# Filling half of the key slots through DRAM and moving the convolution ahead of the score ring

## The chip, the cores and the metric

One Trainium2 chip, all 8 cores, one program on each. Cores 0 to 3 work on the first sequence, 4 to 7 on the second; within a sequence each core produces 256 of the 1024 rows and no core talks to another. The metric is the device time of the slowest core in microseconds, the median over runs.

## The reference, cut to what matters

Two layers over x of shape (2, 1024, 128). The first is a gated one-head attention with an MLP plus a ternary gated feed-forward net. The second, around which the change lies, adds two attentions of 16 heads of 8 and a mixture of experts:

```
xn = layernorm(x)
# a = 1: attention on a convolved input, bfloat16
xs = conv3(xn); xs = xs + xs @ pe_w.T
q, k, v = split(xs @ qkv_w.T)            # 16 heads of 8, by a plain reshape
A = softmax(q @ k.T / sqrt(8)) @ v @ out_w.T
# a = 0: attention in float32, then 8 experts
q, k, v = xn @ Wq, xn @ Wk, xn @ Wv      # 16 heads of 8
o1 = layernorm(xn + (softmax(q @ k.T / sqrt(8)) @ v) @ Wo + bo)
F = layernorm(o1 + sum over the top two experts of gate * (gelu(o1 @ We1 + be1) @ We2 + be2))
out = x + A + F
```

## The kernel before

**First layer (to about 145 us).** The 1024 rows are two blocks of 512. TensorE runs units in the order of FIRST, EARLY, BESIDE and TAIL (lines 85 to 93); the last is m2 of block 1, the second MLP product, in four quarters of 128 rows (`last`, L839). Just ahead of it `normed_turned(0)` (L1003) turns the normalised block 0. VectorE adds each quarter of m2 to x in `last_rows` (L485) and normalises in `layer1_norm` (L496), for block 0 with roots from GpSimd's `inverse_root`.

**Splitting and slots.** The float32 scores of attention a = 0 are made of bfloat16 products. `split_rest` (L621) on VectorE splits the keys and queries into three bfloat16 parts each (`k_parts`, `q_parts`, heads along the partitions, 8 rows a head). Six products of parts (PRODUCTS, L54) are laid side by side in the contracted rows of a head's slot: `kslot` and `qslot` hold for a pair of heads 2 x 48 such rows of 128, and rows for the maxima beside them. A slot is filled by multiplying the parts with a 0/1 selection matrix: three matmuls of 512 columns (L1048) for keys, six of 256 (L1056) for queries, then a ScalarE copy (L1492, L1498). There are 20 fills (SLOTS, L57): 3 in `keys_values(1)`, 12 between the items of the ring's start (FILLS), and 5 in ring steps 0 to 4.

**The convolution.** `convolve` (L629) on VectorE, three instructions a block. Its keys, values and queries are five float32 products on TensorE (L1078, L1090, L1100), each copied by ScalarE, in steps 5 to 9. Keys and queries then go to DRAM (`store_conv`) and return as the slots of a = 1 (`load_conv`, 8 small transfers a group), since their heads are a reshape across rows.

**The ring.** There are 8 groups (4 for each attention) of 4 heads, 8 steps a group, 64 steps in all. A step has key scores for the next step, four matmuls (L1147); one or two peaks; and the sums over values, four (L1160, in two passes each for float32). ScalarE takes the exponentials between (L1542). A peak is a pair of matmuls (L1125) into one of two double banks and a VectorE maximum over 1024 columns (L667); there are 64, and the first 11 with the turn of group 0 run ahead of step 0 (RING_START). The 8 maxima of a group are split in three by GpSimd (`split`, L1668), turned by TensorE (L1132), copied by VectorE (L674), and written by SP into the query slots (L1773); the group's first key scores wait for them. `ring_plan` (L131) fixes the order: two peaks in steps 0, 1, 3, 7, 12, 17, 22 and 27, a group's turn three steps behind its last peak or four ahead of its use. Peak 16, the first of group 2, is in step 3; peak 32, the first of attention a = 1, in step 16, and it waits for `load_conv(0)`.

**SP's queue** issues all transfers in one written order: inputs, selections, half of the expert weights; then for each group the maxima, with the other half of the expert weights (over the selections, when all slots are filled) and `store_conv` behind group 1, `load_conv(0)` and `(1)` behind group 2, `(2)` and `(3)` behind group 3.

**GpSimd** sets `kslot[1]` to ones and `qslot[0]` to zero early (L1605, L1606), makes roots, and sets `va[1]`, the values of a = 1, to one (L1649) behind the split of group 0.

Of the kernel before, what the change touches and what calls it, by code (L numbers as in the profile page):

```python
# [22 lines left out]
BF16 = mybir.dt.bfloat16  # L23

P = 128
D = 128
BATCH, SEQ = 2, 1024
# [38 lines left out]
FILLS = (1, 1, 1, 1, 1, 1, 1, 3, 0, 1, 1, 0)  # L66
UNFILLED = len(SLOTS) - RING_FILLS
# [134 lines left out]
def build(nc, t, out):  # L202
    ctx = ExitStack()
    with ctx:
# [78 lines left out]
        sel_k, sel_q = (a.bitcast(BF16) for a in (hid0[0][:, 0:PARTS * PAIRS * P // 2], hid0[1][:, 0:PARTS * PAIRS * P // 2]))  # L283
# [18 lines left out]
        kb_dram = nc.dram_tensor("kb_dram", (P, SEQ), BF16, kind="Internal").ap()  # L302

# [24 lines left out]
        b_stored, stored = sem("b_stored"), sem("stored")  # L328
        slots_loaded = [sem(f"slots_loaded{g}") for g in range(GROUPS)]
# [39 lines left out]
        def slot_bank(i):  # L369

            return (2, 3)[i % 2] if i < FIRST_SLOTS else (4, 7)[i % 2] if i < UNFILLED else 6
# [8 lines left out]
        def _(dve):  # L380
# [436 lines left out]
        def _(pe):  # L817
# [218 lines left out]
            def fill_slots(first, end):  # L1036

                for i in range(first, end):
                    kind, s, u = SLOTS[i]
                    if i >= 2:  # L1040
                        pe.wait_ge(S["slots_kept"], i if i > UNFILLED else i - 1)
                    bank = slot_bank(i)
                    if kind == "k":
                        pe.wait_ge(landed["sel_k"], 16)
                        pe.wait_ge(S["k_parts_kept"], s + 1)
                        for part in range(PARTS):
                            at = (part * PAIRS + u) * P
                            ins = mm(ps[:, bank, :], sel_k[:, at:at + P], k_parts[:, part, blk(s)], start=part == 0,  # L1048
                                     stop=part == PARTS - 1)
                    else:  # L1050
                        pe.wait_ge(landed["sel_q"], 16)
                        pe.wait_ge(S["q_parts_kept"], 1)
                        for m in range(2):
                            for part in range(PARTS):
                                at = (part * PAIRS + 2 * u + m) * P
# [15 lines left out]
            def conv_keys(s):  # L1071
# [3 lines left out]
                else:  # L1075
                    pe.wait_ge(S["slots_kept"], len(SLOTS))
# [159 lines left out]
            for i, item in enumerate(RING_START):  # L1236
                ring_work(*item)
                fill_slots(filled, filled + FILLS[i])
                filled += FILLS[i]
            pe.wait_ge(S["lv_kept"], 2)  # L1240
            pe.wait_ge(S["slots_kept"], UNFILLED)
# [50 lines left out]
        def _(act):  # L1292
# [223 lines left out]
            fill_slots(FIRST_SLOTS, UNFILLED)  # L1516

# [14 lines left out]


# [19 lines left out]
            def route_exp(n, dst, src):  # L1553
# [3 lines left out]
            beside = {**{n: lambda n=n: fill_slots(UNFILLED + n, UNFILLED + n + 1) for n in range(RING_FILLS)},  # L1557
                      5: lambda: conv_keys(0), 6: lambda: conv_keys(1), 7: lambda: conv_values(0),
                      8: lambda: conv_values(1), 9: conv_queries,
# [309 lines left out]
```

## Time and profile before

| | |
|---|---|
| median of 3 runs | 313.46 us (313.02 to 313.83) |
| the profiled execution's own time | 313.27 us |
| its span, slowest core (1) | 311.5 us; the eight cores 309.0 to 311.5 |
| busy, share of the span | PE 92%, ACT 63%, DVE 62%, POOL 18% |
| chain that ended last, by engine | PE 72%, DVE 10%, ACT 8%, issue 3%, DMA 2%, SP 2% |

The span is the time from the first to the last instruction on a core, and 1.8 us lie around it. PE is TensorE's matmuls, DVE is VectorE, ACT is ScalarE, POOL is GpSimd, SPq is SP's DMA queue. All times in the rows are microseconds from the start of the span unless they are means in ns.

### The profile page before, as it was taken

The page shows a single profiled execution, that of the slowest core. Times are in us where ns is not written, and L with a number is a line of the kernel's source. Part 1 is how long each engine was busy: PE and PEld are TensorE (multiplying, and loading weights), DVE is VectorE, ACT ScalarE, POOL GpSimd, SP SyncE. Part 2 cuts the span into 40 slices and gives each one's busy share as a digit, 9 for nine tenths or more (in the row PEclk, how much of TensorE's full clock was granted, in tenths as well). Part 3 has the DMA queues.
Part 4 walks back from the last instruction along what each step waited for, and adds up shares of the span by engine and source line. Part 5 has one row for each costly group of instructions (what it writes and reads, how often), then busy time and mean ns, then how long its engine had stood idle before and what let it go on. Part 6 is the DMA issues. An engine that isn't in the chain of part 4 may idle for free.

```text
span 311.5 us, 4775 instructions; the slowest of 8 cores (309.0 to 311.5 us)
## 1 busy us (share of the span) xinstructions
PE 287.6 (92%) x1756; PEld 163.1 (52%) x1756; DVE 192.7 (62%) x360; ACT 196.8 (63%) x365; POOL 57.2 (18%) x95
## 2 busy tenths in 40 slices
PE   6999989989999997988897899999999899989993
PEld 2555544555455456857542444633444444449993
DVE  4868993988325110637696865587888994514215
ACT  2579875775535546343574677576868799985452
POOL 0170060030008004210007774101101102000000
PEclk9999999999999999999997999999999999999999
DMA  6984211000003000081000006300100000000000
GB/s 155 337 247 61 73 59 42 0 2 0 0 0 103 0 0 1 2 225 46 2 0 1 3 0 193 123 12 13 19 9 1 2 1 3 0 2 0 3 0 17
DMA packets 11367, 13.67 MB, mean 44 GB/s; under 512 B 5192, under 2 KB 8272, under 8 KB 10960
## 3 DMA queue, kind: packets, MB, share of 16 engines
q1 hardware_dynamic: 11344, 13.37, 15.5%
q8 instruction: 14, 0.23, 0.3%
q14 instruction: 9, 0.07, 0.1%
HBM read 12.86 MB, written 0.46 MB: 43 GB/s over the span
## 4 chain that ended last, share of the span: by engine, by line
PE 72%; DVE 10%; ACT 8%; issue 3%; DMA 2%; SPq 2%; POOL 1%; ACTq 0%; DVEq 0%; POOLq 0%
PE ps L836 17%; PE ps L1125 7%; DVE neg_m L667 6%; PE ps L1147 6%; ACT qk L1542 5%; PE ps L1160 5%; PE ps L1224 5%; PE ps L829 5%; PE ps L845 5%; PE ps L1274 4%; PE ps L977 3%; PE ps L955 2%; DMA cst<-in_consts 2%; PE ps L881 2%; PE ps L1048 2%
## 5 line engine op out<-in xcount | busy, mean ns | idle before, releaser
L667 DVE TENSOR_REDUCE neg_m<-ps 128x1 f32<-128x1024 f32 x64 | 76.2, 1221 | 19.7 <-PE ps L1125 19.6
L1542 ACT ACTIVATE qk<-ps 128x512 f32<-128x512 f32 (+1 forms) x128 | 72.5, 600 | 16.0 <-PE ps L1147 15.6
L836 PE MATMUL ps<-we,wf 128*128 128x512 f32 x128 | 57.5, 595 | 1.3 <-ACT we L1334 1.2
L836 PEld LDWEIGHTS ps<-we,wf 128*128 128x128 f32 x128 | 23.4, 190 | 27.3 <-issue 26.3
L1300 ACT ACT_TABLE_LOAD x23 | 29.5, 1283 | 1.1 <-PEq L1862 0.7
L1147 PE MATMUL ps<-qslot,kslot 128*128 128x256 bf16 x128 | 24.4, 274 | 0.9 <-issue 0.9
L1147 PE MATMUL ps<-qk,kslot 128*128 128x256 bf16 x128 | 23.0, 275 | 0.4
L1147 PEld LDWEIGHTS ps<-qslot,kslot 128*128 128x128 bf16 x128 | 10.6, 97 | 19.5 <-ACT qk L1542 6.6
L1125 PE MATMUL ps<-kslot,qslot 128*128 128x512 bf16 x64 | 19.6, 392 | 1.1 <-ACT kslot L1492 0.9
L1125 PE MATMUL ps<-kslot,qk 128*128 128x512 bf16 x64 | 19.1, 380 | 1.6 <-DVE neg_m L667 1.1
L1160 PE MATMUL ps<-qk,wf 128*32 128x256 f32 x256 | 20.5, 391 | 0.0
L1581 ACT ACTIVATE qk<-ps,cols 128x256 f32<-128x256 f32 x32 | 12.9, 473 | 11.7 <-PE ps L1224 11.7
L1674 POOL CAST m_split<-neg_m 128x8 bf16<-128x8 f32 x8 | 1.7, 212 | 89.6 <-DVE neg_m L667 89.6
L829 PE MATMUL ps<-big,wf 128*128 128x512 f32 x32 | 15.3, 604 | 2.1 <-issue 2.0
L1224 PE MATMUL ps<-stage_t,we 128*128 128x256 f32 x64 | 16.4, 389 | 0.0
L1492 ACT ACTIVATE kslot<-ps,cst 128x512 bf16<-128x512 f32 x16 | 11.0, 687 | 8.5 <-PE ps L1048 8.4
L581 DVE TENSOR_REDUCE nm<-ps 128x1 f32<-128x128 f32 (+7 forms) x8 | 6.1, 758 | 16.3 <-PE ps L957 16.2
L792 DVE SCALAR_TENSOR_TENSOR stage<-ps,gates,stage 128x128 f32<-128x128 f32 x14 | 4.3, 346 | 19.0 <-PE ps L1274 19.0
L1274 PEld LDWEIGHTS ps<-we,qk 128*128 128x128 f32 x128 | 15.3, 192 | 0.3
L1274 PE MATMUL ps<-we,qk 128*128 128x128 f32 x128 | 15.4, 275 | 0.0
L1147 PEld LDWEIGHTS ps<-qk,kslot 128*128 128x128 bf16 x128 | 9.7, 98 | 10.6 <-ACT qk L1542 5.1
L1048 PE MATMUL ps<-big,we 128*128 128x512 bf16 x48 | 13.6, 396 | 0.7 <-DVE big L627 0.6
(239 smaller groups left out, 460.5 us busy)
## 6 DMA issues: line engine op xcount, KB each, us to landing
we<-in_L_ffn_We SPq DMA_DIRECT2D x2, 1024.0 KB, 7.9
wf<-in_wf SPq DMA_DIRECT2D x1, 1280.0 KB, 17.2
rot<-in_rot SPq DMA_DIRECT2D x1, 1024.0 KB, 11.4
wf<-in_wf SPq DMA_DIRECT2D x1, 1024.0 KB, 13.9
w<-in_w SPq DMA_DIRECT2D x1, 960.0 KB, 9.4
we<-in_sel_k SPq DMA_DIRECT2D x1, 768.0 KB, 5.2
we<-in_sel_q SPq DMA_DIRECT2D x1, 768.0 KB, 5.0
w<-in_w SPq DMA_DIRECT2D x1, 580.0 KB, 16.3
```

Of the source, the lines that this page charges most:

```text
L667: v.tensor_reduce(neg_m[:, g % 2, at:at + 1], pair, AX.X, ALU.max, negate=True).then_inc(S["ring_free"], 1)
L829: ins = mm(ps[:, b, :], wf[:, WF[w] + fc * P:WF[w] + (fc + 1) * P], xn_t[:, blk(n)], start=True, stop=True)
L836: ins = mm(ps[:, bank, :], wf[:, at:at + P], src[:, blk(fc)], start=fc == 0, stop=fc == FC - 1)
L845: ins = mm(ps[:, other if other and j % 2 else bank, tile(j)], src[:, fc * BLK + j * P:fc * BLK + (j + 1) * P], weights[:, fc * D:(fc + 1) ...
L1048: ins = mm(ps[:, bank, :], sel_k[:, at:at + P], k_parts[:, part, blk(s)], start=part == 0, stop=part == PARTS - 1)
L1125: ins = mm(ps[:, bank + f, :], qslot[a][:, own_slot(h), tile(qt)], kslot[a][:, h // 2, blk(f)], start=True, stop=True)
L1147: ins = mm(ps[:, score_bank(n), pair * OWN:(pair + 1) * OWN], kslot[a][:, h // 2, tile(s)], qslot[a][:, own_slot(h), :], start=True, stop= ...
L1160: ins = mm(ps[VW * i:VW * (i + 1), 7, 0:OWN], va[a][:, s, GH * (g % GROUPS) + i, :], probs_of(a, step, (i % 2) * 2 * OWN + (i // 2) * OWN, ...
L1224: ins = mm(ps[:, 2 * (e % 2) + half, m * OWN:(m + 1) * OWN], we1[:, at:at + P], o1_t, start=True, stop=True)
L1274: ins = mm(ps[:, bank, tile(j)], qk[:, e % 2, fc * OWN + j * P:fc * OWN + (j + 1) * P], we2[:, at:at + D], start=fc == 0, stop=fc == FC - 1)
L1300: nc.scalar.add_instruction(mybir.InstLoadActFuncSet(name=nc.get_next_instruction_name(), act_func_set_id=TABLES[name], ins=[], outs=[]))
L1542: fn(probs_of(a, step, par * 2 * OWN, 2 * OWN), ps[:, score_bank(n), :], ACT.Exp, scale=HEAD_SCALE[a]).then_inc(S["probs_done"], 1)
```

## The change

Five edits. (1) SLOTS keeps only the 10 fills of groups 0 and 1, and the selections shrink to half; the slots of groups 2 and 3 come through DRAM: SP stores the upper 64 partitions of the parts, product by product (18 transfers of 64 or 32 KB), waits until they have landed, and loads them into the slots by four transfers; peaks of groups 2 and 3 wait for these. (2) The five convolution products move from steps 5 to 9 to between the items of the ring's start. On VectorE the convolution of block 0 moves between the splits of the first keys and the queries, and that of block 1 ahead of the first peak. (3) `normed_turned(0)` moves from ahead of the last m2 into it, between its second and third quarter. (4) GpSimd sets `va[1]` right behind the last root, and sets the upper half of `kslot[0]` to ones early. (5) The second half of the expert weights is loaded behind the maxima of group 0, `store_conv` and `load_conv(0)` behind those of group 1.

```diff
-SLOTS = [("k", 0, 0), ("q", 0, 0), ("k", 1, 0), ("k", 0, 1), ("k", 1, 1)]
-for _g in range(1, GROUPS):
-    SLOTS += [("k", s, u) for u in (2 * _g, 2 * _g + 1) for s in range(2)] + [("q", 0, _g)]
-SLOTS_OF = [3, 10, 15, 20]
+SLOTS = [("k", 0, 0), ("q", 0, 0), ("k", 1, 0), ("k", 0, 1), ("k", 1, 1),
+         ("q", 0, 1), ("k", 0, 2), ("k", 1, 2), ("k", 0, 3), ("k", 1, 3)]
+SLOTS_OF = [3, 10]
-RING_FILLS = 5
+FILLED = PAIRS // 2
-FILLS = (1, 1, 1, 1, 1, 1, 1, 3, 0, 1, 1, 0)
-UNFILLED = len(SLOTS) - RING_FILLS
+FILLS = (1, 1, 0, 1, 0, 1, 1, 2, 0, 0, 0, 0)
+CONV_AT = {2: ("keys", 0), 4: ("keys", 1), 7: ("values", 0), 9: ("values", 1), 10: ("queries", 0)}
...
+        kp_dram = nc.dram_tensor("kp_dram", (P // 2 * N_PRODUCTS, SEQ), BF16, kind="Internal").ap()
+        qp_dram = nc.dram_tensor("qp_dram", (P // 2 * N_PRODUCTS, OWN), BF16, kind="Internal").ap()
...
             split_rest(0, 0, "k_hi_kept", ps[:, 1, :], k_parts, blk(0), "k_parts_kept")
+            convolve(0)
             split_rest(0, 1, "q_hi_kept", ps[:, 0, OWN:2 * OWN], q_parts, slice(0, OWN), "q_parts_kept")
             split_rest(1, 0, "k_hi_kept", ps[:, 1, :], k_parts, blk(1), "k_parts_kept")
-            convolve(0)
+            convolve(1)
...
             for item in RING_START:
-                if item == ("turn", 0):
-                    convolve(1)
                 ring_work(*item)
...
                 for j in range(BT):
+                    if other and j == 2:
+                        normed_turned(0)
                     if other and j >= 2:
                         pe.wait_ge(S["m2_kept"], j)
...
-            for u in [*TAIL[0], *TAIL[1]]:
-                unit(*u)
-            normed_turned(0)
-            for u in TAIL[2]:
-                unit(*u)
+            for units in TAIL:
+                for u in units:
+                    unit(*u)
...
                     if a:
                         pe.wait_ge(slots_loaded[g % GROUPS], 16 * 2 * GH)
+                    elif g < len(SLOTS_OF):
+                        pe.wait_ge(S["slots_kept"], SLOTS_OF[g])
                     else:
-                        pe.wait_ge(S["slots_kept"], SLOTS_OF[g])
+                        pe.wait_ge(p_loaded, 16 * 4)
...
-            steps = (*((n, lambda n=n: fill_slots(UNFILLED + n, UNFILLED + n + 1)) for n in range(RING_FILLS)),
-                     (5, lambda: conv_keys(0)), (6, lambda: conv_keys(1)), (7, lambda: conv_values(0)),
-                     (8, lambda: conv_values(1)), (9, conv_queries), (36, lambda: gather(0)), (39, lambda: project(0, "o", "wo_ready")),
+            steps = ((36, lambda: gather(0)), (39, lambda: project(0, "o", "wo_ready")),
...
                 ring_work(*item)
                 fill_slots(filled, filled + FILLS[i])
                 filled += FILLS[i]
+                if i in CONV_AT:
+                    kind, half = CONV_AT[i]
+                    if kind == "keys":
+                        conv_keys(half)
...
+            g.memset(words(kslot[0][:, FILLED:PAIRS, :]), two_ones).then_inc(S["slots_set"], 1)
...
             inverse_root(0, "l_var", 1, EPS0, "l_rs")
-            def clear_values():
-                pool.wait_ge(S["av_ready"], KT)
-                g.memset(va[1], 1.0).then_inc(S["values_set"], 1)
+            pool.wait_ge(S["av_ready"], KT)
+            g.memset(va[1], 1.0).then_inc(S["values_set"], 1)
...
+            def store_parts(dram, side, parts, ready, n, at):
+                sp.wait_ge(S[ready], n)
+                by_product = dram.rearrange("(h m j) t -> m h j t", h=HEADS // 2, j=HD)
+                for m, pair in enumerate(PRODUCTS):
+                    sp.dma_start(by_product[m][:, :, at], parts[P // 2:P, pair[side], at]).then_inc(p_stored, 16)
+            def load_parts():
+                sp.wait_ge(S["slots_set"], 3)
+                sp.wait_ge(p_stored, 16 * 3 * N_PRODUCTS)
+                by_parity = lambda dram: dram.rearrange("(u p r) t -> p r u t", u=PAIRS - FILLED, p=2)
+                for par in range(2):
+                    rows = slice(64 * par, 64 * par + MROW)
+                    sp.dma_start(kslot[0][rows, FILLED:PAIRS, :], by_parity(kp_dram)[par]).then_inc(p_loaded, 16)
+                    sp.dma_start(qslot[0][rows, par * PAIRS + FILLED:(par + 1) * PAIRS, :], by_parity(qp_dram)[par]
+                                 ).then_inc(p_loaded, 16)
+            store_parts(kp_dram, 1, k_parts, "k_parts_kept", 1, blk(0))
+            store_parts(qp_dram, 0, q_parts, "q_parts_kept", 1, slice(0, OWN))
+            store_parts(kp_dram, 1, k_parts, "k_parts_kept", 2, blk(1))
+            load_parts()
...
-                if g == 1:
+                if g == 0:
                     sp.wait_ge(S["slots_kept"], len(SLOTS))
                     load_first_layers(0)
                     load_second_layers(half)
+                elif g == 1:
                     store_conv()
+                    load_conv(0)
                 elif g == 2:
-                    load_conv(0)
                     load_conv(1)
```

The same CONV_AT loop stands on ScalarE for the copies.

## Rows read from the trace of the kernel before

**Rows 1.** The chain that ended last: start, length, engine and line, 172 to 223.

```profile
172.92 0.60 PE ps L1147 x4
...
175.44 0.75 PE ps L1048 x3
...
187.28 1.06 PE ps L1078 x2
...
192.70 1.08 PE ps L1090 x32
...
197.95 1.92 PE ps L1100 x8
200.75 0.57 PE ps L1160 x8
...
218.63 0.57 PE ps L1160 x8
220.17 0.57 PE ps L1160 x8
222.15 0.57 PE ps L1160 x8
```

**Rows 2.** Timeline, VectorE, later in the ring: start, length, instruction, count, idle before.

```profile
221.53 4.74 DVE L667 TENSOR_REDUCE neg_m<-ps 128x1 f32<-128x1024 f32 x4 [0.32 <-PE ps L1125]
```

**Rows 3.** Timeline, end of the first layer and the splits.

```profile
138.39 0.69 ACT L1348 ACTIVATE qk<-ps,cols 128x512 f32<-128x512 f32 x1 [0.17 <-PE ps L911]
...
139.75 0.65 PE L1007 MATMUL ps<-cst,stage 128*128 128x128 f32 x4 [1.41 <-DVE stage L394]
...
150.13 0.42 DVE L625 TENSOR_TENSOR stage<-ps,big 128x256 f32<-128x256 f32 x1 [1.79 <-ACT big L1511]
...
153.05 0.48 DVE L634 TENSOR_SCALAR big<-big,cols 128x512 f32<-128x512 f32 x1
...
154.35 0.75 DVE L638 SCALAR_TENSOR_TENSOR big<-big,cols 128x511 f32<-128x511 f32 x1
```

**Rows 4.** Timeline, the ring's start, and last a plain split of GpSimd later.

```profile
155.66 9.14 DVE L667 TENSOR_REDUCE neg_m<-ps 128x1 f32<-128x1024 f32 x8 [0.55 <-PE ps L1125]
...
167.41 0.23 PE L1132 MATMUL ps<-ident_b,m_split 128*24 128x128 bf16 x1 [1.86 <-POOL m_split L1678]
...
180.79 0.19 POOL L1674 CAST m_split<-neg_m 128x8 bf16<-128x8 f32 x1 [2.64 <-DVE neg_m L667]
...
181.86 0.19 POOL L1678 CAST m_split<-m_rest 128x8 bf16<-128x8 f32 x1
```

**Rows 5.** Busy time of PE, PEld, DVE, ACT, POOL in a stretch; granted clock, DMA share, GB/s.

```profile
168.00:171.00 3.00, 3.00 (x10) 1.18 (x8) 1.61 (x2) 0.69 (x1) 3.00 (x2) 0.50 0.01 2
```

**Rows 6.** Transfers: a queue's packets, MB and share of 16 engines; an issue, KB, us to landing.

```profile
q1 hardware_dynamic: 11344, 13.37, 15.5%
...
qb_dram<-big SPq DMA_DIRECT2D x1, 64.0 KB, 1.6
```

**Rows 7.** The tile of the keys from DRAM: durations of SP's issues, ns min/median/max.

```profile
L1764 SPq DMA_DIRECT2D kslot<-kb_dram x16: 428/448/450, 205.6 to 225.2; - x16
```

**Rows 8.** Timeline: SP's issue of group 0's maxima, and a wait for a load.

```profile
167.91 1.65 SPq L1773 DMA_DIRECT2D qslot<-m_t  x2
...
210.53 0.60 PE L1125 MATMUL ps<-kslot,qk 128*128 128x512 bf16 x2 [0.36 <-DMA kslot<-kb_dram]
```

**Rows 9.** Timeline, GpSimd and VectorE beside each other, memsets and roots.

```profile
138.59 1.11 DVE L394 TENSOR_SCALAR stage<-big,mv,rs 128x128 f32<-128x128 f32 x4 [1.56 <-POOL rs L1612]
...
167.41 3.51 POOL L1649 MEMSET big<- 128x4096 bf16 x1
...
96.09 3.06 POOL L1636 TENSOR_SCALAR rot<-w,cst 128x128 f32<-128x128 f32 x4
96.20 1.19 DVE L394 TENSOR_SCALAR stage<-big,mv,rs 128x128 f32<-128x128 f32 x4 [1.32 <-POOL rs L1612]
...
22.07 0.31 POOL L1618 TENSOR_SCALAR nrm<-ss 128x8 f32<-128x8 f32 x1 [1.61 <-ACT qk L1382]
```

More of the change, by code:

```diff
@@ L281, in build @@
         x3_own, xb_own, x1_own = (r[10][:, n * OWN:(n + 1) * OWN] for n in range(3))
-        sel_k, sel_q = (a.bitcast(BF16) for a in (hid0[0][:, 0:PARTS * PAIRS * P // 2], hid0[1][:, 0:PARTS * PAIRS * P // 2]))
+        sel_k, sel_q = (a.bitcast(BF16) for a in (hid0[0][:, 0:PARTS * FILLED * P // 2], hid0[1][:, 0:PARTS * FILLED * P // 2]))
         own_wq = sb("own_wq", [P, CHUNKS * P])[:, :]
@@ L328, in build @@
         b_stored, stored = sem("b_stored"), sem("stored")
+        p_stored, p_loaded = sem("p_stored"), sem("p_loaded")
         slots_loaded = [sem(f"slots_loaded{g}") for g in range(GROUPS)]
@@ L369, in slot_bank @@
         def slot_bank(i):
-            return (2, 3)[i % 2] if i < FIRST_SLOTS else (4, 7)[i % 2] if i < UNFILLED else 6
+            return (2, 3)[i % 2] if i < FIRST_SLOTS else (4, 7)[i % 2]
         def probs_of(a, step, at, width):
@@ L1040, in fill_slots @@
                     if i >= 2:
-                        pe.wait_ge(S["slots_kept"], i if i > UNFILLED else i - 1)
+                        pe.wait_ge(S["slots_kept"], i - 1)
                     bank = slot_bank(i)
@@ L1046, in fill_slots @@
                         for part in range(PARTS):
-                            at = (part * PAIRS + u) * P
+                            at = (part * FILLED + u) * P
                             ins = mm(ps[:, bank, :], sel_k[:, at:at + P], k_parts[:, part, blk(s)], start=part == 0,
@@ L1054, in fill_slots @@
                             for part in range(PARTS):
-                                at = (part * PAIRS + 2 * u + m) * P
+                                at = (part * FILLED + 2 * u + m) * P
                                 ins = mm(ps[:, bank, m * OWN:(m + 1) * OWN], sel_q[:, at:at + P], q_parts[:, part, :],
@@ L1239, in _ @@
                 filled += FILLS[i]
+                if i in CONV_AT:
+                    kind, half = CONV_AT[i]
+                    if kind == "keys":
+                        conv_keys(half)
+                    elif kind == "values":
+                        conv_values(half)
+                    else:
+                        conv_queries()
             pe.wait_ge(S["lv_kept"], 2)
-            pe.wait_ge(S["slots_kept"], UNFILLED)
+            pe.wait_ge(S["slots_kept"], len(SLOTS))
             for par in range(2):
@@ L1515, in _ @@
             table("exp")
-            fill_slots(FIRST_SLOTS, UNFILLED)
             def conv_keys(s):
@@ L1531, in conv_queries @@
                 fn(q_b, ps[:, 6, 0:OWN], ACT.Copy).then_inc(S["bq_kept"], 1)
+            filled = FIRST_SLOTS
+            for i in range(len(RING_START)):
+                fill_slots(filled, filled + FILLS[i])
+                filled += FILLS[i]
+                if i in CONV_AT:
+                    kind, part = CONV_AT[i]
+                    if kind == "keys":
+                        conv_keys(part)
+                    elif kind == "values":
+                        conv_values(part)
+                    else:
+                        conv_queries()
             def exps(g, s):
@@ L1555, in route_exp @@
                 fn(dst, src, ACT.Exp).then_inc(S["route_exp"], 1)
-            beside = {**{n: lambda n=n: fill_slots(UNFILLED + n, UNFILLED + n + 1) for n in range(RING_FILLS)},
-                      5: lambda: conv_keys(0), 6: lambda: conv_keys(1), 7: lambda: conv_values(0),
-                      8: lambda: conv_values(1), 9: conv_queries,
-                      53: lambda: route_exp(1, tk[:, 2, :], tk[:, 0, :]),
+            beside = {53: lambda: route_exp(1, tk[:, 2, :], tk[:, 0, :]),
                       56: lambda: route_exp(2, tk[:, 10, 0:OT], tk[:, 9, 0:OT])}
@@ L1683, in _ @@
                 if n == 0:
-                    clear_values()
                     pool.wait_ge(S["l_n"], 1 + BT)
@@ L1757, in load_conv @@
             def load_conv(g):
-                sp.wait_ge(S["slots_set"], 3)
+                sp.wait_ge(S["slots_set"], 4)
                 sp.wait_ge(b_stored, 32)
@@ L1823, in selections @@
 def selections(side):
-    ones = np.zeros((P, PARTS, PAIRS, P), np.uint16)
+    ones = np.zeros((P, PARTS, FILLED, P), np.uint16)
     for m, parts in enumerate(PRODUCTS):
-        for head in range(HEADS):
+        for head in range(2 * FILLED):
             u, par = divmod(head, 2)
```

1 line of the change is left out of this document (removed).

## The prediction

> **What bounds the kernel now.** I read the page's busy table first, then the chain of waits, then the timeline around the ring, since every edit lies between the second block's dense product and the first half of the ring. The reader should see one thing there: in the ring's first steps TensorE itself is the chain. In [rows 1] the first key scores of step 0 start at 172.92 and the sums of step 10 at 200.75, 27.83 us for eleven steps. Between them, behind the sums of each of steps 0 to 4, stands a slot fill (0.75 at 175.44, four more alike), and behind those of steps 5 to 9 a convolution product (keys 1.06, values 1.08, one more of each, and queries 1.92). Undisturbed steps stand lower down: 218.63 to 220.17 is a step with one peak (1.54), 220.17 to 222.15 one with two (1.98). Nothing else separates the two stretches, so what leaves TensorE there shortens the time, as long as VectorE's peaks keep up. Those take 1.185 each back to back (4.74 for four) [rows 2].
>
> **Part 1, block 0 turned inside the last product, first half of the convolution moved up.** TensorE stands idle 1.41 until 139.75 for VectorE's normalisation, then turns block 0 (0.65), then multiplies [rows 3]. The product itself waits only for the last GELU, which ends at 138.39 + 0.69 = 139.08. With the four turns inside, the work is the same and starts at 139.13: 0.6 gained. VectorE then gets the first convolution between two splits: 0.48 + 0.75 + 0.75 and the gaps, 2.05 (153.05 to 155.10). It falls into the idle 1.79 ahead of the query split at 150.13; the rest, 0.3, makes that split and the key split behind it late. The key split feeds the slot that the first peak waits for, so a little over half of the gain is given back or lost again: 0.2 remain, between -0.3 (turns wait anyway, convolution paid) and 0.6. The second convolution takes the place on VectorE that the first one had ahead of the first peak, and costs nothing there: it ends at 155.1, the first peak starts at 155.66 [rows 4].
>
> **Part 2, the ring's start.** Eight peaks run back to back on VectorE, 9.14 from 155.66 to 164.80 [rows 4]. Before, the second convolution then ran on VectorE and GpSimd's split beside it lasted until about 167.35, so the turned maxima came at 167.41, with TensorE idle for 1.86. Alone the split takes 1.26 (180.79 to 182.05). New in this stretch are the two key products, at positions 2 and 4: each exceeds the slot that stood there by 1.06 - 0.75 = 0.3 and cuts into TensorE's lead of two banks; I charge 0.7 for both (0 if the lead covers them, 0.9 if none does). The turn then comes at 164.80 + 0.7 + 1.3 = 166.8. Value products and two slots fill TensorE until then, so it hardly idles. That matters: after the idle 1.86 the granted clock was 0.50 from 168 to 171, the lower of its two levels (1.2 of 2.4 GHz) [rows 5]. Behind the turn follow three peaks (0.44 of TensorE each, the difference of the two kinds of step), the second value product 1.08 and the queries 1.92, 4.5 in all, so the first key scores start at 171.4 against 172.92: **1.5**. At the lower clock throughout, the 4.5 would be up to 9 and the part a loss of 3; at no delay by the key products the gain is 2.2.
>
> **Part 3, steps 0 to 10.** Five fills and five products leave, and with them ScalarE's copies behind each. TensorE alone would need seven steps of 1.54 and four of 1.98 (steps 0, 1, 3 and 7 have two peaks): 18.7 against 27.83, or 9.2 less. VectorE doesn't keep up at first: it gets peak 10 late, behind the queries, and has peaks 11 to 17 within steps 0 to 3. Done with peak 10 at 172.9, it ends peak 17 at 172.9 + 7 x 1.185 = 181.2, and the turn of group 1 in step 4 needs the bank behind that. TensorE would be there at about 179.8. So 1.5 is given back: **7.7**. Without this the term is 9.2; if each of the seven peaks took a whole 1.54 step, 2.5 more would go, and it is 5.2.
>
> **Part 4, the transfers.** SP now issues 18 stores (960 KB) and 4 loads of the same bytes ahead of the first maxima. Nothing in the trace goes through DRAM in this shape; the nearest rows are a 64 KB store that landed in 1.6, small loads that SP issued at 0.45 each, and the queue's total, 13.37 MB in 15.5% of 311.5 us, or 277 KB per us [rows 6, 7]. The three groups of six start at 148 (the end of the first key split, 1.79 before 150.13), 151 and 154, behind each other on SP, the last lands at about 158.5, the loads are issued by 160.5 and land, after 3.5 us of data, at about 166. They are needed at the first peak of group 2, in step 3, at 178: 12 us of cover. SP's wait for the stores holds up only what stands behind it in its queue, the maxima of group 0 first: their copy at 167.4, two issues of 0.82 [rows 8] and a landing of 1.6 give about 170, with 1 us to spare before the first key scores. The upper end for the 960 KB is the 64 KB store repeated in series: 15 x 1.6 = 24. The expert weights are now loaded during steps 0 to 6, ahead of the maxima of group 1; those leave SP at 182.7, land at 185.1 and are needed at 185.5. I take nothing for it, at most 1. The convolved keys and queries are stored and loaded some ten steps earlier, which removes TensorE's wait of 0.36 at 210.53 [rows 8]: **0.4**.
>
> **Part 5, GpSimd.** The memset of the second half's values (3.51) now runs from 138.5, and nobody needs it before 166. It stands beside VectorE's normalisation at 138.59 [rows 9]. The nearest row is 96.09: GpSimd began its multiplications first, VectorE's same four instructions took 1.19 beside them, against 1.11 alone. So I charge nothing (0.1 by that row). The Trainium skill (SBUF — State Buffer, Who interferes with whom) says that the two engines share a port pair under an exclusive lock, and that the one issuing second blocks until the first instruction ends. By that rule the four would wait for the memset, and the time would be that of rival B. The new memset of half the key slots, half of 3.51, fits but for 0.2 into GpSimd's idle 1.61 before 22.07.
>
> **The sum.** 0.2 + 1.5 + 7.7 + 0.4 = 9.8. The profiled execution took 313.27 (span 311.5 and 1.8 around it), 0.2 below the median 313.46; 313.27 - 9.8 = 303.5, against the median 303.7.
>
> **The rivals.**
> A, the maxima of group 0 late behind the loads. If SP needs 0.82 for each store, as for the maxima, instead of 0.45, the last store goes out at 162.7 and lands at 163.5, the last load goes out at 166.8, its data are through at 170.3, and the maxima land behind them, at 172 to 173.5, with TensorE idle and, as at 168 to 171, half a clock behind it: 2 + 1.6 lost, 307.3. For it: everything is on one queue. Against: 16 small loads at 0.45. Chance 0.11.
> B, the normalisation blocked by the memset. The four end at 142.0 + 1.1 = 143.1 instead of 139.7, VectorE's first two additions stand behind them and TensorE's third quarter behind those: the last addition comes 2.5 later, 306.2. Against it stands 1.19 at 96.2. Chance 0.07.
> C, VectorE's peaks bound more than steps 0 to 3 (5.2 in part 3, or the maxima of group 1 late by 1): 306.2. For it: the lead is two banks. Against: single-peak steps leave it 0.35 each. Chance 0.12.
> D, slower: the loads land after the first peak of group 2 asks for them. Place: that peak, in step 3. By the serial bound the stores end at 148 + 18 x 1.6 = 177 and the loads 24 later, at 201; the peak waits 23 and the kernel takes about 327. It makes the kernel slower than before once they land after 178 + 9.8 = 188. Against: 22 us between 166 and there. Chance 0.05.
> E, it does not shorten the steps: something beside fills and products sets the 2.2 to 2.9 us of steps 0 to 9. Then parts 1, 2 and 4 alone give between 2.1 and, at their lower ends, -2.9: about 313. Against: steps of 1.54 with the same other work. Chance 0.04.
>
> **How the numbers follow.** The forecast, 301.5 to 305.5 by the ends of parts 1 to 3, has 0.61. The range 301.5 to 308 takes in A, B and C, leaving out D, E, the far side of A and something better than forecast. About 0.3% is what a measurement here can tell from no change, so faster means below 312.5: forecast, A, B and C, 0.91; same: E, 0.04; slower: D, 0.05.
>
> **What would show it.** Right: first key scores at about 171.4 and sums of step 10 at about 191.5; steps 5 to 10 at 1.54 and 1.98 with no other TensorE line between; no clock row of 0.50 near 168; loads landed before 170; no wait on the keys from DRAM at group 4. Wrong: TensorE waiting at the first key scores for a transfer (A), the normalisation over 2 us (B), waits for peaks beyond step 5 (C), a wait at group 2's first peak (D). The forecast falls if the eleven steps still take over 23 us.

## The result, and the profile after

The changed kernel takes **305.37 us** against 313.46: a ratio of 0.9744, interval 0.9733 to 0.9754. The forecast was 303.7 with a range of 301.5 to 308: the sign and the range held, the middle was 1.7 us too fast. Two of its ten executions, 333.64 and 347.96, had the cores of one die at a mean granted clock of 0.82 to 0.97; they are left out, and so is one like them in e9.

The profiled execution of after took 305.33, with a span of 303.5 on core 7; core 1 of before had 311.5. Cut at four marks that both traces have, those 8.0 us divide so:

| stretch | before | after | difference | forecast |
|---|---|---|---|---|
| start to VectorE's normalisation of block 0 | 138.59 | 139.41 | +0.82 | 0 |
| normalisation to the first peak on VectorE | 17.07 | 18.31 | **+1.24** | -0.2 (parts 1, 5) |
| first peak to the first key scores | 17.26 | 15.57 | -1.69 | -1.5 (part 2) |
| first key scores to the sums of step 10 | 27.83 | 19.99 | **-7.84** | -7.7 (part 3) |
| sums of step 10 to the end | 110.75 | 110.22 | -0.53 | -0.4 (part 4) |

The first line is no work of the change: the eight cores reach that mark at 138.2 to 139.0 before and at 138.2 to 139.4 after. The others are the same on all eight cores of after to 0.03, so one line has the wrong sign, the second. The cores of before are not alike: the third line is 15.58 on cores 4 to 7, and the last is 0.5 to 0.6 shorter on cores 0, 2, 4 and 6 than on the others, both as in after. From the normalisation to the end the cores of before take 170.7 to 172.9, those of after 164.1.

The timeline of core 7 around the end of the first layer and at the first peaks (start, length, engine, line, instruction, count, idle time before it and who ended that):

```profile
139.26 3.51 POOL L1664 MEMSET big<- 128x4096 bf16 x1
139.41 4.01 DVE L398 TENSOR_SCALAR stage<-big,mv,rs 128x128 f32<-128x128 f32 x4 [1.55 <-POOL rs L1630]
143.47 0.66 PE L1012 MATMUL ps<-cst,stage 128*128 128x128 f32 x4 [1.45 <-DVE stage L398]
...
157.72 9.31 DVE L672 TENSOR_REDUCE neg_m<-ps 128x1 f32<-128x1024 f32 x8 [0.48 <-PE ps L1129]
```

The four normalisations took 1.11 before [rows 9] and take 4.01 now, with the memset issued 0.15 ahead of them; they end 0.65 after it. TensorE, which should turn block 0 in passing, is idle for 1.45, about what it was idle before [rows 3]. This is rival B.

The same timeline at the ring's start and in the first steps:

```profile
168.42 0.23 PE L1136 MATMUL ps<-ident_b,m_split 128*24 128x128 bf16 x1 [0.38 <-POOL m_split L1693]
171.03 1.99 PE L1102 MATMUL ps<-big,rot 128*128 128x256 f32 x8 [0.22 <-ACT big L1534]
173.29 0.60 PE L1151 MATMUL ps<-qslot,kslot 128*128 128x256 bf16 x4
...
173.49 3.49 DVE L672 TENSOR_REDUCE neg_m<-ps 128x1 f32<-128x1024 f32 x3 [1.42 <-PE ps L1129]
...
177.18 7.07 DVE L672 TENSOR_REDUCE neg_m<-ps 128x1 f32<-128x1024 f32 x6 [0.20 <-PE ps L1129]
...
183.26 0.22 PE L1136 MATMUL ps<-ident_b,m_split 128*24 128x128 bf16 x1 [0.40 <-DVE neg_m L672]
```

The idle time before the turn of group 0 is 0.38 instead of 1.86 [rows 4], and the key scores follow without a wait. VectorE stands idle for 1.42 ahead of peak 10, which TensorE brings behind the queries (171.03), and the turn of group 1 then waits 0.40 for VectorE.

The clock there (busy time of PE, PEld, DVE, ACT, POOL with counts, granted clock, DMA share, GB/s):

```profile
168.00:171.00 3.00, 2.43 (x39) 1.33 (x37) 1.59 (x3) 1.19 (x2) 2.65 (x5) 1.00 0.84 129
```

It is 1.00, the level of 2.4 GHz, where core 1 of before had 0.50 [rows 5]. The chain that ended last has nine of the eleven sums (L1164) of steps 0 to 10 (at those of steps 3 and 4 it runs over VectorE's maxima); the last two of them:

```profile
191.74 0.57 PE ps L1164 x8
...
193.28 0.57 PE ps L1164 x8
```

They are 1.54 apart, as steps with one peak are far down the ring of before [rows 1]; no fill and no product stands between. SP's queue:

```profile
150.29 3.87 SPq L1787 DMA_DIRECT2D kp_dram<-big  x6
...
158.00 3.74 SPq L1787 DMA_DIRECT2D kp_dram<-big  x6
163.53 0.36 SPq L1796 DMA_DIRECT2D kslot<-kp_dram  x1
...
164.90 0.44 SPq L1797 DMA_DIRECT2D qslot<-qp_dram  x1
...
168.93 1.60 SPq L1809 DMA_DIRECT2D qslot<-m_t  x2
```

and of the keys' and then the queries' two loads the time from issue to landing:

```profile
DMA to landing us min/median/max: 4.6/5.6/6.7
...
DMA to landing us min/median/max: 4.8/5.7/6.6
```

The stores go out at 0.63 each, between the 0.45 and the 0.82 that the prediction weighed. The four loads are issued from 163.53 to 164.90; the last of them lands at 171.5, more than eight us ahead of the first peak of group 2 at 180.06, and SP is free for the maxima at 168.93, as soon as they are turned and copied.

### The profile page after: what moved, and what is told of

Same layout as the page of the kernel before. It is cut to its first block, busy times and chain, and to the rows that moved or that the text cites. A ratio compares the mean times of both kernels' runs of the same rounds, so it can differ in the third digit from the quotient of the medians.

```text
span 303.5 us, 4703 instructions; the slowest of 8 cores (302.3 to 303.5 us)
## 1 busy us (share of the span) xinstructions
PE 280.8 (93%) x1720; PEld 159.7 (53%) x1720; DVE 195.2 (64%) x360; ACT 190.6 (63%) x353; POOL 57.7 (19%) x96
## 4 chain that ended last, share of the span: by engine, by line
PE 70%; DVE 16%; ACT 9%; issue 3%; DMA 1%; POOL 1%; ACTq 0%; DVEq 0%; POOLq 0%
PE ps L839 17%; DVE neg_m L672 8%; PE ps L1129 7%; PE ps L1151 6%; ACT qk L1562 6%; PE ps L1164 6%; PE ps L1226 5%; PE ps L832 5%; PE ps L1284 4%; PE ps L850 4%; PE ps L982 3%; PE ps L960 3%; PE ps L886 2%; DVE stage L398 1%; DMA big<-in_L_attn_x 1%
## 5 line engine op out<-in xcount | busy, mean ns | idle before, releaser
L1562 ACT ACTIVATE qk<-ps 128x512 f32<-128x512 f32 (+1 forms) x128 | 73.5, 600 | 20.4 <-PE ps L1151 19.6
L1164 PE MATMUL ps<-qk,wf 128*32 128x256 f32 x256 | 20.5, 391 | 0.0
L1226 PEld LDWEIGHTS ps<-stage_t,we 128*128 128x128 f32 x64 | 11.2, 190 | 2.0 <-issue 0.4
L398 DVE TENSOR_SCALAR stage<-big,mv,rs 128x128 f32<-128x128 f32 x22 | 9.2, 617 | 4.5 <-POOL rs L1630 4.4
```

What stands on the lines that cost most here:

```text
L398: ins = v.tensor_scalar(dst(j), src(j), mv[:, s, j, 0:1], rs[:, s, j:j + 1], ALU.subtract, ALU.mult)
L1164: ins = mm(ps[VW * i:VW * (i + 1), 7, 0:OWN], va[a][:, s, GH * (g % GROUPS) + i, :], probs_of(a, step, (i % 2) * 2 * OWN + (i // 2) * OWN, ...
L1226: ins = mm(ps[:, 2 * (e % 2) + half, m * OWN:(m + 1) * OWN], we1[:, at:at + P], o1_t, start=True, stop=True)
L1562: fn(probs_of(a, step, par * 2 * OWN, 2 * OWN), ps[:, score_bank(n), :], ACT.Exp, scale=HEAD_SCALE[a]).then_inc(S["probs_done"], 1)
```

## The experiments

Each ran beside the kernel before on the same chip: 313.28 there for e1 to e4, 313.41 for e5 to e8, 312.80 for e9 and e10, 313.40 for e11. Times are medians; edits are to the kernel named.

### The memset: e1, e2, e9, e10

**e1**, the kernel after, the memset earlier by one root:

```diff
             inverse_root(1, "m_var", 2, EPS0, "m_rs")
-            inverse_root(0, "l_var", 1, EPS0, "l_rs")
             pool.wait_ge(S["av_ready"], KT)
+            pool.wait_ge(S["m_n"], 2)
             g.memset(va[1], 1.0).then_inc(S["values_set"], 1)
+            inverse_root(0, "l_var", 1, EPS0, "l_rs")
```

> The changed kernel with one edit: GpSimd sets the second values to one behind the normalisation of block 1 (about 130), not behind the last root (about 138.5). Theory L (the memset, begun first, blocks VectorE's four normalisations until it ends): they take 1.11 instead of 4.01, the first peak comes 1.45 earlier, 303.9 us (303.5 to 304.3). Rival S (the 1.7 us missing from the forecast come from elsewhere, the convolution between the splits or the transfers): 305.4, within 0.3.

303.80 us (ratio 0.9704, 0.9679 to 0.9728). Its timeline, core 0:

```profile
139.64 1.12 DVE L398 TENSOR_SCALAR stage<-big,mv,rs 128x128 f32<-128x128 f32 x4 [1.56 <-POOL rs L1630]
...
142.09 0.60 PE L1012 MATMUL ps<-cst,stage 128*128 128x128 f32 x4
...
156.29 4.67 DVE L672 TENSOR_REDUCE neg_m<-ps 128x1 f32<-128x1024 f32 x4 [0.48 <-PE ps L1129]
```

The normalisations are back at 1.12, TensorE turns block 0 without a wait, and the first peak comes 16.65 behind the normalisation instead of 18.31. From the normalisation to the end all eight cores take 162.4 instead of 164.1: the memset's place alone cost 1.7 us. Without it the kernel stands where the sum of the prediction put it, 9.5 below the kernel before against 9.8, though not by the terms of that sum, as told below.

**e2**, the kernel after, the memset in place but cut in eight:

```diff
-            g.memset(va[1], 1.0).then_inc(S["values_set"], 1)
+            for k in range(KT):
+                ins = g.memset(va[1][:, k], 1.0)
+            ins.then_inc(S["values_set"], 1)
```

> The changed kernel with the memset at its place cut into eight of 0.44. Theory L with a lock held for one instruction: VectorE gets in between pieces, the four normalisations take 1.1 to 2.9, 303.9 to 304.9 us. A lock that GpSimd keeps through instructions that follow each other: 4.0 as before and 305.4.

305.61 us (ratio 0.9761, 0.974 to 0.9782). Timeline of core 1, then of core 3:

```profile
139.27 3.78 POOL L1665 MEMSET big<- 128x512 bf16 x8
139.42 4.28 DVE L398 TENSOR_SCALAR stage<-big,mv,rs 128x128 f32<-128x128 f32 x4 [1.56 <-POOL rs L1630]
```

```profile
139.12 4.07 POOL L1665 MEMSET big<- 128x512 bf16 x8
139.27 2.05 DVE L398 TENSOR_SCALAR stage<-big,mv,rs 128x128 f32<-128x128 f32 x4 [1.56 <-POOL rs L1630]
```

On cores 0, 1, 6 and 7 VectorE does not come in between the pieces: it waits for all eight, 4.28, and the first peak comes 18.59 behind the normalisation. On cores 2 to 5 it comes in after the third piece, its four take 2.05, and the first peak comes at 16.65, as in e1. Each expectation held on four cores. The time is that of the slower four, so cutting is no remedy to count on; what decides which cores let VectorE in is open.

**e9** asks why 96.20 in [rows 9] had shown no delay, though GpSimd had issued first there too. The kernel after, with the last eighth of the values set by that row's instruction:

```diff
-            g.memset(va[1], 1.0).then_inc(S["values_set"], 1)
+            same = w1[:, W1["qkv"]:W1["qkv"] + D].rearrange("p (h w) -> p h w", w=VW)
+            for i in range(4):
+                ins = g.tensor_scalar(va[1][:, 0, 4 * i:4 * i + 4, :], same, 0.0, 1.0, ALU.mult, ALU.add)
+            ins.then_inc(S["values_set"], 1)
```

The other seven eighths are a memset at e1's place.

> The kernel after, with seven eighths of the values set by a memset between the two last roots and the last eighth, 512 columns, behind the last root by four GpSimd tensor_scalars of 128x128 (weights times zero plus one), the instruction that stood beside the normalisation in [rows 9] at 96.09. Theory: it is the memset that shuts VectorE out, a tensor_scalar does not: the four normalisations take 1.1 to 1.3 and the time is 303.7 to 304.0 us. Rival: whatever GpSimd issues first shuts it out, and 96.20 was chance: the normalisations take 1.1 plus 1.8 to 2.3, 303.9 to 305.4 us.

303.79 us (ratio 0.9705, 0.9679 to 0.9731). Timeline:

```profile
139.44 1.08 POOL L1668 TENSOR_SCALAR big<-w 128x128 bf16<-128x128 f32 x4
...
139.46 1.14 DVE L398 TENSOR_SCALAR stage<-big,mv,rs 128x128 f32<-128x128 f32 x4 [1.56 <-POOL rs L1630]
```

GpSimd is 0.02 ahead and busy for the same time, and VectorE takes 1.14. So in this place a memset of GpSimd shuts VectorE's tensor_scalar out, and a tensor_scalar of GpSimd does not. One thing differs besides the instruction: its four last 0.30 each and the pieces of e2 0.52, and a memset as short was not run.

**e10**, the kernel after, the memset in place, in float32 words:

```diff
-            g.memset(va[1], 1.0).then_inc(S["values_set"], 1)
+            g.memset(big[:, 2 * SEQ:4 * SEQ], two_ones).then_inc(S["values_set"], 1)
```

> The kernel after, with the memset at its place behind the last root but written as 2048 float32 words instead of 4096 bfloat16 values, which should take 1.8 instead of 3.51. Theory: a memset shuts VectorE out whatever its type, so the normalisations take 1.8 - 0.15 + 0.65 = 2.3 us; of the 2.9 us that they were longer in the kernel after only 1.66 reached the first peak, so 1.2 us are covered and the time is 303.7 to 304.1 us. Rival: bfloat16 is what shuts VectorE out: the normalisations take 1.1 to 1.3 us, with 303.7 to 303.9 us as well; the row, not the time, tells the two apart. Second rival: nothing of it is covered: 304.9 to 305.1 us.

303.74 us (ratio 0.9706, 0.9677 to 0.9736). Timeline:

```profile
139.19 1.80 POOL L1664 MEMSET big<- 128x2048 f32 x1
...
139.34 2.30 DVE L398 TENSOR_SCALAR stage<-big,mv,rs 128x128 f32<-128x128 f32 x4 [1.55 <-POOL rs L1630]
...
155.98 2.35 DVE L672 TENSOR_REDUCE neg_m<-ps 128x1 f32<-128x1024 f32 x2 [0.48 <-PE ps L1129]
```

Shut out again, for 1.2, whatever the type; but the first peak comes 16.64 behind the start of the normalisation, as in e1. So 1.2 us are covered: in the trace of e1 VectorE's first and third additions wait 0.64 and 0.50 for TensorE, slack that can take it up. The same bytes in half the time make the place harmless.

### The parts that stood outside the memset: e4, e5

**e4**, the kernel before, block 0 turned inside the last product, as in the diff of the change, and nothing else.

> The kernel before with the turn of block 0 inside the last product alone, the memset where it was. Part 1 of the prediction: the product starts at the last GELU's end instead of behind normalisation and turns, 0.6 less, 312.9 us (312.6 to 313.2). Rival: the four quarters wait for VectorE's additions anyway, 313.5.

312.48 us (ratio 0.9983, 0.9969 to 0.9998): 0.1 to 1.0 gained; the two expectations, 312.9 and 313.5, are closer together than the times can tell. The timeline of core 1 tells them apart:

```profile
138.86 1.11 DVE L394 TENSOR_SCALAR stage<-big,mv,rs 128x128 f32<-128x128 f32 x4 [1.56 <-POOL rs L1612]
...
155.36 3.49 DVE L667 TENSOR_REDUCE neg_m<-ps 128x1 f32<-128x1024 f32 x3 [0.55 <-PE ps L1125]
```

On all eight cores the first peak comes 16.50 behind the normalisation, where before had 17.07: the wait goes, and 0.57 is gained for 0.6 expected.

**e5**, the kernel before, VectorE's two convolutions moved as in the change, the products left in steps 5 to 9:

```diff
             split_rest(0, 0, "k_hi_kept", ps[:, 1, :], k_parts, blk(0), "k_parts_kept")
+            convolve(0)
...
-            convolve(0)
+            convolve(1)
...
-                if item == ("turn", 0):
-                    convolve(1)
```

> The kernel before with the two convolutions of VectorE alone moved: that of block 0 between the key and the query split, that of block 1 ahead of the first peak; the five products on TensorE stay in steps 5 to 9. Theory (part 2 of the prediction): GpSimd's split of group 0 lasts 1.26 instead of 2.55 because no convolution runs beside it, the turned maxima come at about 166.1 instead of 167.41, no stretch at half the clock follows, and the first key scores come 1.3 to 1.8 earlier; 0.3 is paid at the splits: 311.8 to 312.3 us against 313.3. Rival: the split is long for another reason, or the maxima's way is not what the first key scores wait for: 313.3 to 313.6 us.

311.10 us (ratio 0.9925, 0.9912 to 0.9939): 2.3 gained, more than either theory had. Timeline, core 5:

```profile
156.31 9.14 DVE L668 TENSOR_REDUCE neg_m<-ps 128x1 f32<-128x1024 f32 x8 [0.48 <-PE ps L1124]
...
166.84 0.23 PE L1131 MATMUL ps<-ident_b,m_split 128*24 128x128 bf16 x1 [0.62 <-POOL m_split L1677]
...
170.67 0.60 PE L1146 MATMUL ps<-qslot,kslot 128*128 128x256 bf16 x4 [0.90 <-ACT qslot L1497]
```

The turn comes 10.53 behind the first peak instead of 11.75, as expected, and the first peak 17.21 behind the normalisation instead of 17.07. The expectation named the stretch at half the clock behind the turn, but priced it too low: 3.83 to the key scores instead of 5.51 on core 1 of before. That is the clock. On cores 4 to 7 of before it did not fall; core 7 of **the kernel before** in the same windows and timeline:

```profile
168.00:171.00 3.00, 2.16 (x13) 1.08 (x11) 2.97 (x3) 1.87 (x3) 3.00 (x2) 1.00 0.01 2
```

```profile
167.23 0.23 PE L1132 MATMUL ps<-ident_b,m_split 128*24 128x128 bf16 x1 [1.86 <-POOL m_split L1678]
...
171.06 0.60 PE L1147 MATMUL ps<-qslot,kslot 128*128 128x256 bf16 x4 [0.90 <-ACT qslot L1498]
```

Same idle 1.86, clock 1.00, and 3.83 from turn to key scores. The half clock cost core 1 the other 1.68.

### Where fills and products went: e6, e7, e8

**e6**, e1 with the queries' product one position later, behind peak 10:

```diff
-CONV_AT = {2: ("keys", 0), 4: ("keys", 1), 7: ("values", 0), 9: ("values", 1), 10: ("queries", 0)}
+CONV_AT = {2: ("keys", 0), 4: ("keys", 1), 7: ("values", 0), 9: ("values", 1), 11: ("queries", 0)}
```

> The kernel after, with the memset of the second half's values between the two last roots, and the queries' product behind peak 10 instead of ahead of it. Theory (part 3 of the prediction): peak 10 reaches VectorE late behind the queries, so VectorE ends peak 17 late and the turn of group 1 waits; with peak 10 some 2 us earlier VectorE ends peak 17 up to 0.9 earlier, and the idle 0.45 and 0.40 of TensorE at peak 12 and at that turn go: 302.9 to 303.4 us against 303.8. Rival: the steps are bound by the exponentials and the way of the maxima, not by peak 10: 303.7 to 303.9 us.

**302.76 us** (ratio 0.9656, 0.9643 to 0.9669), the fastest of all runs, 2.6 below the kernel after and 1.0 below e1. From the first peak to the key scores it takes 15.13 (e1: 15.56), from there to the sums of step 10 19.51 (19.93; read from timelines, which put the sums 0.07 earlier than the chain above). Timeline:

```profile
169.16 2.36 DVE L672 TENSOR_REDUCE neg_m<-ps 128x1 f32<-128x1024 f32 x2 [0.40 <-PE ps L1129]
...
180.73 0.22 PE L1136 MATMUL ps<-ident_b,m_split 128*24 128x128 bf16 x1 [0.40 <-DVE neg_m L672]
```

Peaks 9 and 10 run back to back (169.16), but the turn of group 1 still waits 0.40: seven peaks on VectorE bind it, not peak 10 alone.

**e7**, e1 without the 18 stores and 4 loads; peaks of groups 2 and 3 wait for the early memsets instead, and use what these left.

```diff
-            store_parts(kp_dram, 1, k_parts, "k_parts_kept", 1, blk(0))
-            store_parts(qp_dram, 0, q_parts, "q_parts_kept", 1, slice(0, OWN))
-            store_parts(kp_dram, 1, k_parts, "k_parts_kept", 2, blk(1))
-            load_parts()
...
-                        pe.wait_ge(p_loaded, 16 * 4)
+                        pe.wait_ge(S["slots_set"], 3)
```

> The kernel after, with the memset between the two last roots, and without the 18 stores and 4 loads of the key and query slots: the slots of groups 2 and 3 hold what the early memsets left there, and their peaks and scores run on that. Theory (part 4 of the prediction): the transfers lie wholly beside other work: 303.7 to 303.9 us, the same as with them. Rival A in small: the maxima of group 0 or the expert weights stand behind the loads on SP's queue and the first key scores wait for them: 302.8 to 303.4 us.

303.50 us (ratio 0.9683, 0.967 to 0.9697), 0.3 below e1 on another chip, with the intervals overlapping. It fell between the two expectations, and the times cannot tell it from zero. The traces can: from the normalisation to the end the eight cores take 162.39 to 162.42, those of e1 162.42 to 162.45. The transfers cost 0.03.

**e8**, e1 with the five products back in steps 5 to 9; everything else, the fills through DRAM too, as after.

```diff
-CONV_AT = {2: ("keys", 0), 4: ("keys", 1), 7: ("values", 0), 9: ("values", 1), 10: ("queries", 0)}
+CONV_AT = {}
...
-            steps = ((36, lambda: gather(0)), (39, lambda: project(0, "o", "wo_ready")),
+            steps = ((5, lambda: conv_keys(0)), (6, lambda: conv_keys(1)), (7, lambda: conv_values(0)),
+                     (8, lambda: conv_values(1)), (9, conv_queries), (36, lambda: gather(0)), (39, lambda: project(0, "o", "wo_ready")),
```

> The kernel after, with the memset between the two last roots, and the five convolution products back in steps 5 to 9 (VectorE's convolutions and the fills through DRAM stay as in the kernel after). Theory of the prediction: the ring's start is TensorE's work behind the turn, so it shortens by the 0.7 of the key products and the 3.0 of the value and query products, and the give-back of up to 1.5 goes too, while steps 5 to 9 grow by the products' 6.2: 304.8 to 306.3 us. Rival: the start is set by the way of the maxima (split, turn, copy, transfer, some 5 us from the turn to the first key scores), the products filled idle time there, and leaving them out shortens it by no more than 0.7, with the wait of 0.4 at the turn of group 1: 308 to 309.3 us. Second rival: the products cost the same wherever they stand: 303.8 us.

310.84 us (ratio 0.9908, 0.988 to 0.9936), 7.0 above e1 and 1.5 above the worst that was expected. Timeline of TensorE on core 7, then its windows, and last a window of core 6:

```profile
166.34 0.23 PE L1136 MATMUL ps<-ident_b,m_split 128*24 128x128 bf16 x1 [1.69 <-POOL m_split L1697]
...
168.42 0.60 PE L1129 MATMUL ps<-kslot,qslot 128*128 128x512 bf16 x2 [0.89 <-DVE neg_m L672]
170.53 0.73 PE L1151 MATMUL ps<-qslot,kslot 128*128 128x256 bf16 x4 [1.51 <-DMA qslot<-m_t]
...
197.33 0.64 PE L1164 MATMUL ps<-qk,wf 128*32 128x256 f32 x8
...
206.13 0.39 PE L1151 MATMUL ps<-qslot,kslot 128*128 128x256 bf16 x2 [1.18 <-DMA qslot<-m_t]
```

```profile
170.00:172.00 2.00, 1.47 (x7) 0.83 (x8) 0.62 (x1) 1.05 (x2) 1.82 (x3) 0.72 0.58 92
172.00:174.00 2.00, 2.00 (x11) 0.85 (x13) 1.85 (x2) 0.60 (x3) 1.45 (x2) 0.50 0.96 314
...
172.00:174.00 2.00, 2.00 (x23) 0.78 (x16) 2.00 (x3) 1.72 (x4) 1.43 (x2) 1.00 1.03 386
```

On core 7 the start is 0.84 shorter without the products (first peak at 155.81, key scores at 170.53): the maxima need 4.19 from the turn to the query slots, and TensorE is idle three times, 1.69 for GpSimd's split, 0.89 for VectorE and 1.51 for the maxima. Behind that the clock falls to 0.50. The steps are 6.87 longer (170.53 to 197.33 against 19.93), and the maxima of group 2 come 1.18 late, which was in no expectation.

Part of this is the clock, which fell on cores 0, 1, 5 and 7 and stayed at 1.00 on cores 2, 3, 4 and 6. On these four the steps take 25.39, so the products cost 5.46 there, and the start is 0.75 to 1.52 shorter. From the normalisation to the end they take 3.9 to 5.4 more than e1, which would be 307.7 to 309.2: the rival's price. The rest of the 7.0 is the clock and the late maxima of core 7.

The way of the maxima is not the whole of the wait at the start. On every core the key scores begin 0.1 to 0.5 behind the landing of the last load from DRAM (170.25 on core 7), so the maxima may have waited behind the loads, as rival A had it; no run here separates the two.

The five fills can be read by comparing with e5: at the full clock the steps take 25.39 here and 27.75 there, 2.36 less.

### Without the cover: e3, e11

**e3**, the kernel before with the memset moved behind the last root, and nothing else.

> The kernel before with the memset's move alone. There TensorE turns block 0 ahead of the last product, so all of a blocked normalisation is on the path. Theory L: 4.0 instead of 1.11, 313.5 + 2.9 = 316.4 us (315.8 to 316.8). Rival S: 313.5, within 0.3.

335.86 us. Timeline, core 3:

```profile
139.15 4.01 DVE L394 TENSOR_SCALAR stage<-big,mv,rs 128x128 f32<-128x128 f32 x4 [1.56 <-POOL rs L1612]
...
143.21 1.11 PE L1007 MATMUL ps<-cst,stage 128*128 128x128 f32 x4 [4.30 <-DVE stage L394]
```

As expected the normalisations take 4.01, and here TensorE has nothing else. Cores 0, 1, 6 and 7 end at 314.9 to 315.6. On these the first peak comes 22.4 to 22.8 behind the normalisation instead of 17.07: 2.9 of the 5.4 to 5.7 is the delay, the rest comes with a clock of 0.72 over 138 to 150, and no stretch behind the first peak is longer than in before. The other four cores end near 334, more than was expected; windows of core 3:

```profile
138.00:150.00 12.00, 7.70 (x40) 6.75 (x39) 6.41 (x14) 3.25 (x4) 4.50 (x2) 0.72 0.29 89
150.00:160.00 10.00, 8.99 (x43) 6.07 (x42) 7.05 (x19) 3.97 (x8) 0.00 (x0) 0.86 0.01 2
160.00:310.00 150.00, 144.61 (x1024) 67.58 (x1023) 96.04 (x123) 99.83 (x180) 24.20 (x58) 0.81 0.08 20
```

**e11** is e3 with e10's words.

> The kernel before with the memset behind the last root alone, as in e3, but written in 2048 float32 words, so that it lasts 1.8 and the four normalisations 2.3 instead of 4.01; TensorE, which has nothing else then, is idle for about 2.6 instead of 4.30. Theory: what made e3 so slow, a clock of 0.81 for the rest of the kernel on some cores, follows the long idle of TensorE; with 2.6 it does not come, and only the delay is left: 314.2 to 314.8 us against 313.3 before. Rival: the clock falls with the memset at this place whatever its length: about 334 us, the slow cores at a mean clock near 0.90. Second rival: the delay is covered and nothing is lost: 313.3 us.

315.03 us (ratio 1.0053, 1.0036 to 1.007), 0.2 above the first expectation. Timeline, core 0:

```profile
138.56 2.30 DVE L394 TENSOR_SCALAR stage<-big,mv,rs 128x128 f32<-128x128 f32 x4 [1.55 <-POOL rs L1612]
...
140.91 1.11 PE L1007 MATMUL ps<-cst,stage 128*128 128x128 f32 x4 [2.59 <-DVE stage L394]
```

With 2.59 of idle time instead of 4.30 no core keeps a low clock: in all six executions every mean is 0.985 or more. On cores 1, 2, 3, 5 and 7 the first peak comes 18.26 behind the normalisation, late by the 1.19 of the delay; on cores 0, 4 and 6 it comes at 19.8 to 19.9, with a clock that falls to 0.50 from 142 to 144. So without the turn inside the product the delay is not covered: 1.2 in words, and 5.4 to 5.7 in e3 on the cores whose clock came back, against 1.7 in the kernel after.

That the edit of e3 brings the lasting low clock is not shown. All four of its executions have it and none of the 13 of the kernel before beside it, but cores at 0.82 to 0.97 stand in the kernel after and in e9 too, without that edit.

## Why the prediction was right and where it was wrong

**Part 5 failed.** It put the memset at 0.1, because the nearest row, 96.20, showed VectorE's same four instructions at 1.19 beside GpSimd's multiplications. The row was the same instruction on VectorE, but not on GpSimd. The runs show in its place: a memset holds VectorE's tensor_scalar until it ends (4.01 beside 3.51, 2.30 beside 1.80; beside eight pieces 4.28 on four cores and 2.05 on the others), four tensor_scalars do not (1.14 beside 1.08). The 1.7 that the forecast missed is this term. The Trainium skill (SBUF — State Buffer, Who interferes with whom), named in the prediction, speaks of an exclusive lock on a shared port pair, and the trace agrees for the memset in one piece. The same section says that issue order and not the shape of the operation decides who blocks; e9 measured otherwise, with GpSimd first by the recorded starts as in the kernel after (0.02 and 0.15 ahead), and the measurement decides.

**Rival B**, at 0.07, is what happened, at a smaller price: 1.7 (e1 against after) instead of 2.5. It left out the slack of the additions behind, which takes up the first 1.2 (e10). That 305.37 still lies inside the forecast's own 301.5 to 305.5 is luck.

**Part 1** held in its mechanism, with one size off: the turn inside the product gains 0.57 (e4) for 0.6, the convolution between the splits costs 0.14 (e5) for 0.4, and 0.43 remain in e1 for 0.2.

**Part 2** came out at 1.69 for 1.5, but by luck and not by its own terms. Up to the turn the key products cost 0.17 (eight peaks in 9.31 instead of 9.14), not 0.7, and the turn comes 10.70 behind the first peak where before had 11.75: 1.05 gained. Behind it the prediction had 4.5 (its three terms add up to 4.3; with the turn's own 0.23 they do), and after needs 4.87. That is 1.04 more than the 3.83 of e5 and of core 7 of before, which have two fills there in place of the products. So the two cancel: cores 4 to 7 of before already had 15.58 from the first peak to the key scores, as after. On those four cores part 2 gained nothing; on the slowest the gain is what the half clock had cost it, 1.68. The prediction named that clock and priced what it would cost if it came again, but not what it had cost before.

**Part 3** held: 7.84 for 7.7, and the same on all eight cores, sums 1.54 apart. (By its own figures its two terms are 9.1 and 1.4, not 9.2 and 1.5; the difference stays 7.7.) VectorE ends peak 10 at 174.7 (173.49 and 1.185) and the turn waits for peak 17 until 183.26, 8.6 later; the prediction had 172.9 and 181.2, 8.3 apart. Its reason was right only in part: with peak 10 ahead of the queries (e6) 0.42 of the 1.5 came back in the steps, and another 0.43 ahead of them, about 1.0 in the time.

What it did not see is how parts 2 and 3 hang together. e8 shows that at the full clock the products cost 5.46 in the steps and 0.75 to 1.52 at the start, where they fill TensorE's waits; with them there, no core's clock falls at the start in the profiled execution of after. Taking fills and products off the steps was worth the forecast because the start had waits to fill.

**Part 4** held in what it costs: the last load lands at 171.5, forecast 166 (the stores start 2.3 later than there and go out at 0.63 each, and the loads take 4.6 to 6.7), past the 170 that was named as a sign, but with cover to spare; neither A nor D came in the time, and e7 puts the transfers at 0.03. The wait at 210.53 is gone; it stood on cores 1, 3, 5 and 7 of before alone, and the other four gained nothing from it. **C and E** did not come either.

## What to carry to other kernels

Take the price of two engines beside each other from a row in which both have the same instruction; the other engine's row of another instruction says nothing, and where a rule and such a row disagree the risk deserves more than 0.07. A memset that has to stand there is written in the widest words (1.8 instead of 3.51) or put behind an earlier instruction of its own engine; cutting it helped on half of the cores only. Work that TensorE has to do anyway was cheaper here where it waits for a round trip of other engines, and the clock can gain by it as well (0.50 behind the waits on four cores of e8, 1.00 on all of the kernel after). A term read on the slowest core is checked on the others: what half of the cores do not have is not gained on them.

## What was not expected of the hardware

Eight short memsets in a row kept VectorE out to the end on four cores (4.28) and let it in after the third on the other four (2.05), in one execution of one program.

After TensorE's idle 1.86 the clock was 0.50 on core 1 and 1.00 on core 7 of the same execution; after the waits in e8 it was 0.50 on core 7 and 1.00 on core 6. After 4.30 (e3) it was 0.72 over 138 to 150 on cores 0 and 3 alike, then 1.00 on core 0 and, from 160 on, 0.81 on core 3. In e3's four runs four or six cores were hit, other ones each time, always in pairs (0 and 1, 2 and 3, 4 and 5, 6 and 7); after 2.59 (e11) it fell on three cores and came back on all. What decides which cores are hit is open; no run here was made for it.
